# Fourth layer's recurrence: coefficient series beside the projections, half-angle cosines, logarithm for the reciprocal, gate folded into the weights

**Profile.** One profiled execution on the slowest core, in us unless ns is written; L12 is line 12 of the kernel. 1 busy time (PEld: TensorE's weight loads), 2 busy tenths in 40 slices (PEclk: granted clock), 3 DMA queues, 4 the chain that ended last, 5 costly groups with the idle time before them and its releaser, 6 DMA issues. The chain is left out here.

```text
span 1712.8 us, 23749 instructions
## 1 busy us (share of the span) xinstructions
PE 1466.1 (86%) x8010; PEld 1127.1 (66%) x8010; DVE 1026.5 (60%) x2226; ACT 537.6 (31%) x1220; POOL 221.1 (13%) x341
## 2 busy tenths in 40 slices
PE   6999999999999838608999999998989899898026
PEld 4788888888878726404777777776876566685014
DVE  3676666666672431164887878777243478542794
ACT  3333333333320102104444444434021355422401
POOL 1000000000000061362111211112000000000120
PEclk9999999999999775758999999999989999899557
DMA  4000000000000314502000000000210200000000
GB/s 176 13 19 9 9 18 9 18 9 18 0 19 2 145 35 143 199 14 71 22 7 1 28 1 22 0 1 1 93 56 0 83 1 1 13 1 25 0 0 25
DMA packets 17194, 56.10 MB, mean 33 GB/s; under 512 B 3946, under 2 KB 7866, under 8 KB 15968
## 3 DMA queue, kind: packets, MB, share of 16 engines
q1 hardware_dynamic: 10976, 47.96, 8.1%
q0 software_dynamic: 3840, 5.14, 0.9%
q10 hardware_dynamic: 2304, 2.10, 0.4%
HBM read 51.10 MB, written 9.44 MB: 35 GB/s over the span
## 5 line engine op out<-in xcount | busy, mean ns | idle before, releaser
L555 ACT ACTIVATE arena<-acc,nmax 128x128 f32<-128x128 f32 (+7 forms) x128 | 94.8, 741 | 280.0 <-DVE nmax L632 260.0
L477 PE MATMUL acc<-arena,v 128*128 128x128 f32 x1152 | 149.3, 275 | 0.0
L632 DVE TENSOR_REDUCE nmax<-acc 128x1 f32<-128x128 f32 (+7 forms) x128 | 96.8, 756 | 85.7 <-PE acc L456 84.0
L477 PEld LDWEIGHTS acc<-arena,v 128*128 128x128 f32 x1152 | 143.1, 192 | 5.0 <-issue 0.2
L455 PE MATMUL acc<-kt,arena 128*128 128x512 f32 (+3 forms) x384 | 145.2, 487 | 0.0
L180 ACT ACTIVATE ht<-acc,modc 128x128 f32<-128x128 f32 x128 | 49.5, 454 | 276.7 <-PE acc L170 276.2
L1422 PE MATMUL acc<-v,xn 128*128 128x256 f32 x576 | 135.3, 380 | 0.3 <-ACT o L1527 0.3
L1520 ACT ACTIVATE arena<-acc,nmax 128x256 f32<-128x256 f32 (+7 forms) x128 | 94.3, 739 | 109.0 <-DVE nmax L1639 108.5
L1422 PEld LDWEIGHTS acc<-v,xn 128*128 128x128 f32 x576 | 108.3, 190 | 15.8 <-ACT o L1527 0.5
L1392 PE MATMUL acc<-k,wmod 128*128 128x512 f32 (+3 forms) x288 | 109.9, 503 | 4.3 <-ACT arena L1520 2.4
L1639 DVE TENSOR_REDUCE nmax<-acc 128x1 f32<-128x256 f32 (+7 forms) x128 | 95.0, 755 | 29.4 <-PE acc L1393 23.2
(11 more groups left out here) (335 smaller groups left out, 2864.0 us busy)
## 6 DMA issues: line engine op xcount, KB each, us to landing
wexp<-in_l_wexp SPq DMA_DIRECT2D x16, 768.0 KB, 5.3
wmod<-in_wmod SPq DMA_DIRECT2D x4, 1536.0 KB, 7.6
early<-in_l_wqkv SPq DMA_DIRECT2D x14, 385.0 KB, 3.0
wo<-in_l_wo SPq DMA_DIRECT2D x2, 2048.0 KB, 7.9
arena<-in_arena SPq DMA_DIRECT2D x1, 3072.0 KB, 12.8
arena<-in_arena SPq DMA_DIRECT2D x1, 2310.0 KB, 8.6
slots_in<-zero SPq DMA_DIRECT2D x4, 512.0 KB, 13.3
rows<-slots_in ACTq DMA_DIRECT2D x16, 128.0 KB, 2.1
```

The costliest lines, as they stand in the source:

```text
L477: last = pe.matmul(V[:, (i % 4) * P:(i % 4) * P + P], v[b][:, j, :], probs_t[:, s % 2, j, :], start=(j == 0), stop=(j == causal_blocks(i) ...
L555: act.activation(probs[:, s % 2, 0:n], S[s % 2][:, 0:n], ACT.Exp, bias=nmax[:, s % 2:s % 2 + 1], accum_out=rsum[:, s % 2:s % 2 + 1]).then_ ...
L632: dve.tensor_reduce(nmax[:, s % 2:s % 2 + 1], S[s % 2][:, 0:n], AX_X, ALU.max, negate=True).then_inc(maxed, 1)
```

**Old kernel.**

- median of 3 executions: 1716.09 us (1711.8 to 1716.45)
- profiled execution: 1714.46 us
- its span: 1712.8 us
- TensorE busy: 1466.1 us (86%)
- VectorE busy: 1026.5 us (60%)
- ScalarE busy: 537.6 us (31%)
- GpSimd busy: 221.1 us (13%)
- recurrence, first to last instruction: 1571.3 to 1681.0 us

**Task.**

```python
xh = x @ W_in + b_in
gate_x = sigmoid(block_diag(xh, W_gx, b_gx))
gate_a = sigmoid(block_diag(xh, W_ga, b_ga))
log_a_re = -8.0 * gate_a * softplus(a_real)
log_a_im = a_imag * gate_a
a    = exp(complex(log_a_re, log_a_im))
a_sq = exp(complex(2 * log_a_re, 2 * log_a_im))
xc = complex(*split(xh, 2)) * gate_x
xc = sqrt(1.0 - a_sq) * xc
h = linear_scan(a, xc)
out = concatenate([h.real, h.imag]) @ W_out + b_out
...
x = x + ga * out          # ga: the layer's gate, one number per column
```

**Change tried.** The exponential that the series needs becomes ScalarE's first operation; the projections are made and kept by halves of the tokens, the first channel half by ScalarE and the second by VectorE, between pieces of the series. Cosines come from the square of the half angle's sine. The complex root is written as `(whole + i*zi) / sqrt(2*whole)`; the factor is an exponential of a logarithm, and the reciprocal goes. GpSimd's five multiplies go to VectorE. The layer's gate is multiplied into `W_out` and the bias, and the bias is added to `x` early. In the tile loop, the scaling of a tile comes after the next tile's add, and the transposes stand two tiles back.

```diff
 # GpSimd
-            TT(xh[:, 0, :], xh[:, 0, :], gx[:], ALU.mult)
-            TT(xh[:, 1, :], xh[:, 1, :], gx[:], ALU.mult).then_inc(from_pool, 1)
...
-            TT(g1[:], xh[:, 1, :], sr[:], ALU.mult).then_inc(from_pool, 1)
...
-            TT(g2[:], yr[:], sin1[:], ALU.mult).then_inc(from_pool, 1)
...
-            TT(g1[:], f1[:], sin1[:], ALU.mult).then_inc(from_pool, 1)
 # TensorE
-            for m in range(KT):
-                for n in range(CHUNKS):
+            for n in range(CHUNKS):
+                for m in range(KT):
...
-            pe.wait_ge(kept, KT)
             for g in (1, 0):
                 for n in range(CHUNKS):
+                    pe.wait_ge(first_kept, n + 1)
+                    pe.wait_ge(second_kept, n + 1)
...
+            pe.wait_ge(gated, 2)
             pe.wait_ge(ready, 2)
             for i in range(TILES):
+                if i >= 4:
+                    pe.wait_ge(added, i - 3)
...
-                if 3 <= i < TILES - 1:
-                    pe.wait_ge(added, i - 2)
-                if i >= 1:
-                    norm.turn(pe, i - 1, turn_banks)
+                if i >= 2:
+                    norm.turn(pe, i - 2, turn_banks)
 # ScalarE
+            act.wait_ge(c_ready, 1)
+            act.activation(c[:, 2:3], c[:, 1:2], ACT.Exp, scale=-1.0).then_inc(a_exp, 1)
+            for n in range(CHUNKS):
+                act.wait_ge(projected, KT * n + 1)
+                act.activation(xh[:, 0, half_of(n)], ps[:, 2 * n, :], ACT.Identity, bias=cols[:, 0:1]).then_inc(first_kept, 1)
...
-            for n, (dst, src) in enumerate(((cos2, f2), (sin2, f1))):
-                act.wait_ge(angle, n + 1)
-                act.activation(dst[:], src[:], ACT.Sin, scale=TURN).then_inc(waved, 1)
+            act.activation(half[:], f2[:], ACT.Sin, scale=0.5 * TURN).then_inc(waved, 1)
+            act.activation(sin2[:], f2[:], ACT.Sin, scale=TURN).then_inc(waved, 1)
+            act.activation(half[:], half[:], ACT.Square).then_inc(waved, 1)
+            act.activation(sin1[:], phi[:], ACT.Sin, scale=TURN).then_inc(waved, 1)
+            act.activation(cos1[:], phi[:], ACT.Sin, scale=0.5 * TURN).then_inc(waved, 1)
...
+            act.activation(cos1[:], cos1[:], ACT.Square).then_inc(waved, 1)
+            act.activation(cos1[:], cos1[:], ACT.Copy, scale=-2.0, bias=1.0).then_inc(waved, 1)
             act.activation(m2[:], m1[:], ACT.Sqrt).then_inc(rooted, 1)
-            act.activation(sr[:], k1[:], ACT.Sqrt, scale=0.5).then_inc(rooted, 1)
+            act.activation(w[:], whole[:], ACT.Ln, scale=2.0).then_inc(w_done, 1)
+            act.activation(w[:], w[:], ACT.Exp, scale=-0.5).then_inc(w_done, 1)
 # VectorE
+            keep_second(0)                     # between two steps of the series
...
+            keep_second(1)                     # behind the series
+            TT(w_out[:], w_out[:], gate3.to_broadcast([P, KT, D]), ALU.mult).then_inc(gated, 1)
+            after(TT(b_out[:], b_out[:], core.gate[:, 0, :], ALU.mult))
+            TT(x[:], x[:], b_out[:].rearrange("p (a n) -> p a n", a=1).to_broadcast([P, TILES, D]), ALU.add).then_inc(gated, 1)
...
-            after(dve.reciprocal(m1[:], sr[:]))
-            after(STT(out=si[:], in0=zi[:], scalar=0.5, in1=m1[:], op0=ALU.mult, op1=ALU.mult))
+            TT(p1[:], xh[:, 0, :], whole[:], ALU.mult).then_inc(step, 1)
+            after(TT(turns[:], xh[:, 1, :], whole[:], ALU.mult))
+            TT(yr[:], p1[:], p2[:], ALU.subtract).then_inc(step, 1)
+            after(TT(yi[:], yi[:], turns[:], ALU.add))
+            dve.wait_ge(w_done, 2)
+            TT(yr[:], yr[:], w[:], ALU.mult).then_inc(step, 1)
+            after(TT(yi[:], yi[:], w[:], ALU.mult))
...
-            add_gated(dve, core, 0, b_out, out_loaded, 32, gated, bo_done, [ps[:, i % 4, 0:D] for i in range(TILES)],
-                      outed, added, norm)
+            for i in range(TILES):
+                dve.wait_ge(outed, i + 1)
+                TT(x[:, i, :], ps[:, i % 4, 0:D], x[:, i, :], ALU.add).then_inc(added, 1)
+                if i >= 1:
+                    norm.scale(dve, i - 1)
+                dve.wait_ge(added, i + 1)
+                norm.stats(dve, i)
+            norm.scale(dve, TILES - 1)
```

More of the change, by code:

```diff
@@ L2226, in recurrence_l3 @@
         r2 = buf("r2")
[L2227 to L2232, removed]
+        turns = buf("turns")
+        whole = buf("whole")
+        f2 = buf("f2")
         keep = buf("keep")
@@ L2239, in recurrence_l3 @@
         ones = buf("ones", (P, FRAMES))
[L2240 to L2243, removed]
+        half = buf("half")
+        sin2 = buf("sin2")
         sin1 = buf("sin1")
         cos1 = buf("cos1")
-        sin2 = buf("sin2")
-        cos2 = buf("cos2")
         zr = buf("zr")
@@ L2251, in recurrence_l3 @@
         m2 = buf("m2")
-        sr = buf("sr")
-        si = buf("si")
+        w = buf("w")
+        p1 = buf("p1")
+        p2 = buf("p2")
+        yr = buf("yr")
+        yi = buf("yi")
+        s1 = buf("s1")
         h = buf("h", (P, KT, TOKENS))
-        gated = buf("gated", (P, 2, D))
         out_loaded = core.sem("r_out_loaded", ctx)
         projected = core.sem("r_projected", ctx)
-        kept = core.sem("r_kept", ctx)
+        first_kept = core.sem("r_first_kept", ctx)
+        second_kept = core.sem("r_second_kept", ctx)
         gates = core.sem("r_gates", ctx)
-        gated_act = core.sem("r_gated_act", ctx)
+        ga_done = core.sem("r_ga_done", ctx)
+        gx_done = core.sem("r_gx_done", ctx)
         step = core.sem("r_step", ctx)
@@ L2266, in recurrence_l3 @@
         waved = core.sem("r_waved", ctx)
+        z_done = core.sem("r_z_done", ctx)
         squared = core.sem("r_squared", ctx)
+        summed = core.sem("r_summed", ctx)
         rooted = core.sem("r_rooted", ctx)
[L2269 to L2274, removed]
+        k_done = core.sem("r_k_done", ctx)
+        w_done = core.sem("r_w_done", ctx)
         ready = core.sem("r_ready", ctx)
@@ L2278, in recurrence_l3, with half_of @@
         added = core.sem("r_added", ctx)
-        bo_done = core.sem("r_bo", ctx)
+        gated = core.sem("r_gated", ctx)
         turn_banks = [ps[:, b, :] for b in (4, 5)]
         block = ctx.enter_context(nc.Block(no_gpsimd_drain=True))
+        def half_of(n):
+            return slice(n * BANK, n * BANK + BANK)
         @block.sync
@@ L2295, in _ @@
             pool.memset(base[:], 0.0).then_inc(keep_done, 1)
-            TT = pool.tensor_tensor
-            pool.wait_ge(gated_act, 2)
-            TT(xh[:, 0, :], xh[:, 0, :], gx[:], ALU.mult)
-            TT(xh[:, 1, :], xh[:, 1, :], gx[:], ALU.mult).then_inc(from_pool, 1)
-            pool.wait_ge(from_pool, 1)
-            pool.wait_ge(rooted, 2)
-            TT(g1[:], xh[:, 1, :], sr[:], ALU.mult).then_inc(from_pool, 1)
-            pool.wait_ge(waved, 4)
-            pool.wait_ge(from_dve, 1)
-            TT(g2[:], yr[:], sin1[:], ALU.mult).then_inc(from_pool, 1)
-            pool.wait_ge(from_dve, 2)
-            TT(g1[:], f1[:], sin1[:], ALU.mult).then_inc(from_pool, 1)
             for i in range(TILES):
@@ L2315, in _ @@
             pe.wait_ge(core.early_in, 64)
-            for m in range(KT):
-                for n in range(CHUNKS):
+            for n in range(CHUNKS):
+                for m in range(KT):
                     for k in range(KT):
-                        last = pe.matmul(ps[:, 2 * m + n, :], w_in[:, k, m * P:m * P + P],
+                        last = pe.matmul(ps[:, 2 * n + m, :], w_in[:, k, m * P:m * P + P],
                                          ht[:, k, n * BANK:n * BANK + BANK], start=(k == 0), stop=(k == KT - 1))
                     last.then_inc(projected, 1)
-            pe.wait_ge(kept, KT)
             for g in (1, 0):
                 for n in range(CHUNKS):
+                    pe.wait_ge(first_kept, n + 1)
+                    pe.wait_ge(second_kept, n + 1)
                     for k in range(KT):
@@ L2327, in _ @@
                                          start=(k == 0), stop=(k == KT - 1))
-                last.then_inc(gates, 1)
-            pe.wait_ge(out_loaded, 32)
+                    last.then_inc(gates, 1)
+            pe.wait_ge(gated, 2)
             pe.wait_ge(ready, 2)
             for i in range(TILES):
+                if i >= 4:
+                    pe.wait_ge(added, i - 3)
                 for k in range(KT):
@@ L2335, in _ @@
                 last.then_inc(outed, 1)
-                if 3 <= i < TILES - 1:
-                    pe.wait_ge(added, i - 2)
-                if i >= 1:
-                    norm.turn(pe, i - 1, turn_banks)
-            norm.turn(pe, TILES - 1, turn_banks)
+                if i >= 2:
+                    norm.turn(pe, i - 2, turn_banks)
+            for i in range(TILES - 2, TILES):
+                norm.turn(pe, i, turn_banks)
         @block.scalar
         def _(act):
[L2344 to L2354, removed]
             act.wait_ge(c_ready, 1)
```

(149 more changed lines are left out.)

**Outcome.** Change in run time: -1.7%.

The changed kernel takes 1683.83 us (median of 4 runs, 1682.96 to 1685.94) where the kernel before, timed with it, takes 1714.12 us: a ratio of 0.9825, 95% interval 0.9805 to 0.9845, or 30.3 us less.

A forecast was written before the change was run, and what follows sets the result against it. The prediction took VectorE's chain in the fourth layer's recurrence to set the end. It summed 21.8 us saved up to `h` and 6 us behind it to 28 us, so 1688 us, range 1681 to 1695.

The forecast's parts named there:

- The start: Head of the fourth layer's recurrence: with ScalarE's exponential first, VectorE's full-size work begins near 1585.5 instead of 1598.2 us.
- The list: VectorE's full-size work up to `h`: about 47.5 us against 56.5, without the 6.55 us reciprocal; `h` ready at 1633.
- The logarithm and the exponential: On ScalarE, with their table loads: should end by 1610 us, while VectorE still forms `yr` and `yi`.
- GpSimd: In the recurrence: GpSimd multiplies are gone, beside which a VectorE pass took 3.24 us; passes now counted at 1.23 us.
- the sum is VectorE's new list: Fourth layer's recurrence: VectorE sets the end, so its new operations, added up, give the time; `h` 21.8 us earlier.
- The tail: Behind `h`: about 20.5 us instead of 26.5, 6 us saved, with about 2 us a tile instead of 2.73.
- With the 2.7 us of bias work gone from its head: Start of the stretch behind `h`: bias work moves ahead into the recurrence, taking 2.7 us away there.
- partly held to 2.6 by PE at half clock: Tile loop behind `h`: TensorE at half clock holds some tiles to 2.6 us instead of about 2 us.
- The feared slowing of VectorE by ScalarE's added passes: Recurrence: some fifteen VectorE passes slow from 1.23 to 3.24 us, 30 us, ending at 1718 us; held unlikely, slower 0.01.

**Why the prediction was right, and where a step of it was not.**

The prediction gave 1688 us (1681 to 1695), by 21.8 us saved up to the end of `h` and 6 us behind it. Measured were 1683.8 us, and in the recurrence 22.3 and 7.3 us. The main cause is the one it named, VectorE's chain: from the point where the complex root is formed to the end of `h` VectorE is busy for 35.66 of 36.08 us, and it came to that point 11.5 us sooner and needed 10.8 us less from there on; behind `h`, the loop over eight token tiles and what surrounds it were shorter by 7.3 us.

- The start. It said that ScalarE's exponential, taken first, lets the coefficient series run beside the projections, so that VectorE takes up the gates 14.2 us into the recurrence (1585.5 less the 1571.3 at which the recurrence began before). Measured: 14.19 us, after 26.93. With only the exponential put back behind the sigmoids, `h` came 7.76 us later.
- The list. It said that 47.5 us of VectorE work follow instead of 56.5, mostly for want of the 6.55 us reciprocal. Measured: 46.95 us, 0.59 of them a wait. With only the reciprocal put back, `h` came 6.61 us later, so none of it had been hidden. The logarithm and the exponential were to be done by 1610 us; they ended at 1609.1, 1.4 us before they were needed.
- GpSimd. It counted as gain that VectorE passes no longer run beside GpSimd multiplies, where one took 3.24 instead of 1.23 us. With two of the five multiplies put back on GpSimd, `h` came 1.79 us later, although VectorE had two passes less. It did not count what the first GpSimd multiplies did to the coefficient series: beside the second of them a one-column operation of VectorE took 2.26 us instead of 0.16, and the series took 7.0 us, where it took 4.7 with the exponential put back late and no multiply on GpSimd. The Trainium skill (SBUF — State Buffer, "SBUF: two separate sides") says that the port pair which the two engines share is an exclusive lock, held for the whole instruction. The trace agrees: VectorE's pass and its scan ended 1.09 and 2.16 us after the GpSimd multiply beside them, and the one-column operation 0.01 us after it.
- The step that failed is "the sum is VectorE's new list". In the head that isn't so. ScalarE runs from the last sigmoid through two exponentials, two table loads, two sines and a square without a gap, and VectorE waits 0.59 us for it ahead of `zr`, the first operation of the complex root. ScalarE's sigmoids in turn wait for TensorE's gate products, which had waited 0.64 us for VectorE to keep its second half of the projections, behind the series. With the gate and bias work taken out of the head, VectorE began 2.92 us sooner, waited 2.21 us at that place, and `h` was ready at the same time (61.16 against 61.14 us). That VectorE's list gave nearly the right time there is luck: both engines reached `zr` within 0.6 us of each other.
- The tail, from `h` to the next part, took 19.3 us against 20.5 predicted, with two terms wrong in opposite ways. "With the 2.7 us of bias work gone from its head" was worth 0.4: VectorE's first operation on a tile came 2.69 us after `h` before and 2.30 after, since the first tile's product now stands in that gap. And "partly held to 2.6 by PE at half clock" did not happen: tiles took 1.82 us instead of 2.73, which over the seven steps from tile to tile is 6.4 us, where the prediction's terms leave 3.3 (26.5 less 20.5 less 2.7). TensorE, busy for 3.28 of the first 3.40 us behind `h` at a granted clock of 0.50 (1.2 GHz), had 0.97 (nearly all at 2.4 GHz) in the 8 us after that. From a tile's two transposes to the end of the four matmuls behind them TensorE needed 2.39 us at 0.50 in the kernel before, and 1.31 at 1.00 here; that the lower level, had it lasted, would have held the loop above 1.82 us is an estimate from these two, and no run tests it. The clock's rise did not shorten the loop by itself: with the old loop put back a tile took 2.73 us at either clock level, and with the scaling alone put back next to its statistics 2.28 us, the tail 3.26 us longer.
- The feared slowing of VectorE by ScalarE's added passes is not there: beside ScalarE, VectorE's full-size two-operand passes took 1.20 to 1.23 us as before.

The three pieces taken back one at a time (exponential, reciprocal, tail) lengthen the recurrence by 7.8, 6.4 and 7.3 us, 21.5 of the 29.6 us gained. Of the rest, the two multiplies account for 1.8 us, if the pieces add up. About 6 us, which the cosines from half angles, the work by halves of the tokens, the other three multiplies and the dropped waits share, were not tried apart. In the traces the coefficient series, no longer held up by GpSimd, is 2.4 us shorter, but VectorE took on the two multiplies that had held it up, 1.22 us each.

**What to carry to other kernels.**

Where one engine works through a long chain, time its list pass by pass, and then ask of each engine that feeds it when it arrives: work put ahead of a wait is free, and work taken from ahead of it gives nothing. A slow VectorE operation is well exchanged for two ScalarE passes and their table loads if VectorE has as much other work before it needs the result. A small result that goes to another engine and back should be asked for one iteration late, and GpSimd was no relief for VectorE here: a two-operand operation that VectorE began while a GpSimd multiply ran, be it a full-size pass, a scan or one column, did not end before the multiply did.

**What the runs showed that was not expected.**

A scan on VectorE is held up by a GpSimd multiply as a plain pass is: 4.31 us beside it against 2.29 us alone. And TensorE's clock behind a long idle stretch did not come back at the same time in kernels that gave TensorE the same work. In the kernel before, after 66.5 us of idling, TensorE was busy for 3.75 us with the first eight matmuls, and the granted clock was 0.50 until 11.2 us behind `h`. With gate, bias and tile loop put back, after 44.8 us of idling, it was busy for 3.75 us with the same eight, and the granted clock was 1.00 from 4 to 6 us behind `h` and 0.50 again from 8 to 12. What decided is not shown.
